# Attention of 32 heads: two pairs of score banks, probabilities turned in two halves, a ring of two PSUM banks

## The edit

The scores get two pairs of banks, used in turn by the block's parity, so scores of block b wait for the subtraction of block b-2, not of b-1. The turned probabilities get one bank in place of two: the transposes of a block are done in two halves, before and after the step's turn and projection, and each half is copied out by itself; on ScalarE the second copy stands behind the exponential and the projection's copy. The ring has two banks in place of three.

```diff
-        s_ps = ps("s", [P, 2, 2, HG2, S])
-        t_ps = ps("t", [P, 4, 2, P])
+        s_ps = [ps(f"s{b}", [P, 2, 2, HG2, S]) for b in range(2)]
+        t_ps = ps("t", [P, 2, 2, P])
         heads = ps("heads", [P, W])
-        ring = [ps(f"ring{b}", [P, W]) for b in range(3)]
+        ring = [ps(f"ring{b}", [P, W]) for b in range(2)]
...
-            return ring[at[key] % 3]
+            return ring[at[key] % 2]
...
-            i = at[key] - 3
+            i = at[key] - 2
             if i >= 0:
                 pe.wait_ge(act_out if by_act[i] else dve_out, count[order[i]])
...
             def score(b):
-                if b:
-                    pe.wait_ge(shifted, b)
+                if b >= 2:
+                    pe.wait_ge(shifted, b - 1)
...
-            def turn_probs(b):
-                if b:
-                    pe.wait_ge(pt_ready, b)
+            def turn_probs(b, h):
+                if b or h:
+                    pe.wait_ge(pt_ready, 2 * b + h)
                 pe.wait_ge(probs_ready, b + 1)
                 for jp in range(2):
-                    for gp in range(4):
-                        g = 2 * (gp % 2)
-                        last = nc.tensor.transpose(t_ps[:, gp, jp, :], sc[:, b % 3, gp // 2, jp, g:g + 2, :],
+                    for gp in range(2):
+                        last = nc.tensor.transpose(t_ps[:, gp, jp, :], sc[:, b % 3, h, jp, 2 * gp:2 * gp + 2, :],
                                                    env.ident[:])
                 last.then_inc(t_full, 1)
...
             for s in range(STEPS2):
                 if 2 <= s < B + 2:
-                    turn_probs(s - 2)
+                    turn_probs(s - 2, 0)
                 for t in turns.get(s, ()):
                     turn(t)
                 if s in project:
                     projection(project[s])
+                if 2 <= s < B + 2:
+                    turn_probs(s - 2, 1)
                 if s + 1 < B:
                     score(s + 1)
...
-            def probs_out(b):
-                act.wait_ge(t_full, b + 1)
-                nc.scalar.activation(pt[:, b % 2], t_ps[:], ACT.Copy).then_inc(pt_ready, 1)
+            def probs_out(b, h):
+                act.wait_ge(t_full, 2 * b + h + 1)
+                nc.scalar.activation(pt[:, b % 2, 2 * h:2 * h + 2], t_ps[:], ACT.Copy).then_inc(pt_ready, 1)
...
             for s in range(STEPS2):
                 if 2 <= s < B + 2:
-                    probs_out(s - 2)
+                    probs_out(s - 2, 0)
                 if s < B:
                     exponent(s)
...
                     elif project[s][0] == "q":
                         queries_out(project[s])
+                if 2 <= s < B + 2:
+                    probs_out(s - 2, 1)
```

More of the change, by code:

```diff
@@ L1924, in score @@
                 pe.wait_ge(k_block_ready, b + 1)
-                if b:
-                    pe.wait_ge(shifted, b)
+                if b >= 2:
+                    pe.wait_ge(shifted, b - 1)
                 for jp in range(2):
                     for h in range(2):
-                        last = nc.tensor.matmul(s_ps[:, h, jp], q[HALF[h], n % 2, b % NB2, 2 * jp:2 * jp + 2, :],
+                        last = nc.tensor.matmul(s_ps[b % 2][:, h, jp], q[HALF[h], n % 2, b % NB2, 2 * jp:2 * jp + 2, :],
                                                 k_block[HALF[h], b % 4], start=True, stop=True)
                 last.then_inc(s_full, 1)
-            def turn_probs(b):
-                if b:
-                    pe.wait_ge(pt_ready, b)
+            def turn_probs(b, h):
+                if b or h:
+                    pe.wait_ge(pt_ready, 2 * b + h)
                 pe.wait_ge(probs_ready, b + 1)
                 for jp in range(2):
-                    for gp in range(4):
-                        g = 2 * (gp % 2)
-                        last = nc.tensor.transpose(t_ps[:, gp, jp, :], sc[:, b % 3, gp // 2, jp, g:g + 2, :],
+                    for gp in range(2):
+                        last = nc.tensor.transpose(t_ps[:, gp, jp, :], sc[:, b % 3, h, jp, 2 * gp:2 * gp + 2, :],
                                                    env.ident[:])
@@ L1949, in mix @@
                     pe.wait_ge(y_ready, t)
-                pe.wait_ge(pt_ready, b + 1)
+                pe.wait_ge(pt_ready, 2 * b + 2)
                 for gp in range(4):
@@ L2110, in shift @@
                 dve.wait_ge(s_full, b + 1)
-                nc.vector.tensor_reduce(mx[:], flat(s_ps[:]), AX.X, ALU.max).then_inc(mx_done, 1)
+                nc.vector.tensor_reduce(mx[:], flat(s_ps[b % 2][:]), AX.X, ALU.max).then_inc(mx_done, 1)
                 dve.wait_ge(mx_done, b + 1)
                 if b >= 3:
-                    dve.wait_ge(t_full, b - 2)
-                nc.vector.tensor_tensor(flat(sc[:, b % 3]), flat(s_ps[:]), wide(mx), ALU.subtract).then_inc(shifted, 1)
+                    dve.wait_ge(t_full, 2 * b - 4)
+                nc.vector.tensor_tensor(flat(sc[:, b % 3]), flat(s_ps[b % 2][:]), wide(mx), ALU.subtract).then_inc(shifted, 1)
             def total(b):
```

## The program it belongs to

```python
Q = query @ Wq + bq; K = key @ Wk + bk; V = value @ Wv + bv
Q = Q.reshape(B, S, NUM_KV, GROUPS, HEAD_DIM).transpose(0, 2, 3, 1, 4)
K = K.reshape(B, S, NUM_KV, HEAD_DIM).transpose(0, 2, 1, 3)
V = V.reshape(B, S, NUM_KV, HEAD_DIM).transpose(0, 2, 1, 3)
scores = jnp.einsum('bhgqd,bhkd->bhgqk', Q, K) * scale
w = jax.nn.softmax(scores, axis=-1)
y = jnp.einsum('bhgqk,bhkd->bhgqd', w, V).transpose(0, 3, 1, 2, 4).reshape(B, S, EMBED)
...
x = x + tanh(g_xattn[2]) * (y @ Wo + bo)
```

## The kernel as it stood

| | us |
|---|---|
| time, median of 3 (lowest, highest) | 2603.06 (2601.56, 2605.46) |
| the profiled execution's own time | 2608.64 |
| its span | 2606.9 |
| TensorE busy in the span | 2328.9 (89%) |
| VectorE busy | 1853.8 (71%) |
| ScalarE busy | 1309.3 (50%) |
| GpSimd busy | 1113.3 (43%) |

### Its profile

The page is one execution under the profiler, slowest core; times in us unless marked ns, Lnnn a source line. Parts: engine busy times, 40 slices in busy tenths (PEclk is TensorE's granted clock), DMA queues, the critical chain, the costliest instruction groups (busy, mean ns, idle before and its releaser), DMA issues. The chain is left out here.

```text
span 2606.9 us, 42675 instructions
## 1 busy us (share of the span) xinstructions
PE 2328.9 (89%) x16496; PEld 1264.7 (49%) x16496; DVE 1853.8 (71%) x3026; ACT 1309.3 (50%) x2539; POOL 1113.3 (43%) x914
## 2 busy tenths in 40 slices
PE   5899999999999999789877997759898896899999
PEld 3455655555555555345444544324444444334444
DVE  6667676777676766567658996648888884887765
ACT  5444444444444444245533454547767673456665
POOL 5323242323242421122335442554665653466665
PEclk8899999999999999899988998879999998899999
DMA  5010101010101000200010001010000000210000
GB/s 196 15 41 1 42 1 42 1 42 2 42 1 42 1 33 1 68 25 17 9 64 9 5 1 31 1 47 17 17 25 17 17 13 2 85 61 17 17 17 17
DMA packets 27545, 71.92 MB, mean 28 GB/s; under 512 B 3218, under 2 KB 12050, under 8 KB 25548
## 3 DMA queue, kind: packets, MB, share of 16 engines
q1 hardware_dynamic: 27340, 69.14, 7.5%
HBM read 63.89 MB, written 4.19 MB: 26 GB/s over the span
## 5 line engine op out<-in xcount | busy, mean ns | idle before, releaser
L456 PE MATMUL a_ring<-a_w,a_ot 128*128 128x512 bf16 x1536 | 343.9, 381 | 0.0
L380 PE MATMUL a_ring<-x_high,a_w 128*128 128x512 bf16 x1024 | 317.4, 382 | 0.0
L3217 PE MATMUL f_ring<-f_xt,f_wgu 128*128 128x512 bf16 x896 | 234.5, 384 | 1.6 <-DVE f_part L3380 0.6
L3380 DVE SCALAR_TENSOR_TENSOR f_part<-f_ring,f_s_cols,f_part 128x512 f32<-128x512 f32 x224 | 167.9, 750 | 91.9 <-ACT f_part L3290 87.7
L300 POOL TENSOR_TENSOR a_q_r<-a_q_se,a_minus_half 128x16 f32<-128x16 f32 x32 | 92.8, 2901 | 326.2 <-DVE a_q_se L721 326.2
L456 PEld LDWEIGHTS a_ring<-a_w,a_ot 128*128 128x128 bf16 x1536 | 145.9, 98 | 174.5 <-issue 9.1
L3290 ACT ACTIVATE f_part<-f_ring,f_s_cols 128x512 f32<-128x512 f32 x224 | 153.3, 686 | 120.5 <-PE f_ring L3217 120.5
L3154 POOL TENSOR_TENSOR f_part<-f_part 128x512 f32<-128x512 f32 x112 | 159.6, 1425 | 120.4 <-DVE f_part L3380 120.4
L380 PE MATMUL a_ring<-x_low,a_w 128*128 128x512 bf16 x512 | 195.3, 381 | 0.0
L543 ACT ACTIVATE a_sc<-a_sc 128x1024 f32<-128x1024 f32 x32 | 33.8, 1057 | 317.3 <-DVE a_sc L666 317.3
L3230 PE MATMUL f_out<-f_wd,f_h 128*128 128x512 bf16 x672 | 181.6, 381 | 3.2 <-POOL f_h L3159 3.2
(11 more groups left out here) (390 smaller groups left out, 5537.1 us busy)
## 6 DMA issues: line engine op xcount, KB each, us to landing
staged<-in_w SPq DMA_DIRECT2D x7, 2560.0 KB, 8.9
staged<-in_f_w SPq DMA_DIRECT2D x14, 768.0 KB, 4.1
x_res<-in_x SPq DMA_DIRECT2D x4, 1024.0 KB, 13.5
e_c_f<-in_ctx SPq DMA_DIRECT2D x8, 512.0 KB, 3.6
last_rows_f<-in_ctx SPq DMA_DIRECT2D x16, 256.0 KB, 2.9
last_ct<-in_ctxT SPq DMA_DIRECT2D x16, 256.0 KB, 2.7
out_x<-x_res SPq DMA_DIRECT2D x16, 256.0 KB, 2.0
a_w<-in_ctxT SPq DMA_DIRECT2D x3, 1024.0 KB, 12.8
```

Of the source, the lines that this page charges most:

```text
L380: last = nc.tensor.matmul(out[:], wg[a][:, cols:cols + HD0], env.xt[b][:, c, (k % NS) * W:(k % NS + 1) * W], start=(c == 0 and i == 0), st ...
L456: last = nc.tensor.matmul(out[:], ot[a][:, h, t * P:(t + 1) * P], wg[b][:, WO0 + h * D:WO0 + (h + 1) * D], start=(h == 0 and i == 0), stop ...
L3217: last = nc.tensor.matmul(bank(key)[:], wgu[:, c, i, k * P:(k + 1) * P], xt[p][:, n % 2, k, :], start=(p == 0), stop=(p == 1))
L3380: nc.vector.scalar_tensor_tensor(acc, bank(key)[:], s_cols[:, s % C3, i, k:k + 1], acc, ALU.mult, ALU.add).then_inc(dve_out, 1)
```

## Measured

Change in run time: +1.5%.

| | before | after |
|---|---|---|
| time, median (lowest, highest), us | 2602.31 (2601.49, 2605.46) | 2641.56 (2641.03, 2642.97) |
| ratio, 95% interval | | 1.0147 (1.0134, 1.0161) |
| span of the profiled execution, us | 2606.9 | 2640.8 |
| first to last maximum over the scores, us | 1565.67 - 1363.64 = 202.03 | 1601.79 - 1361.70 = 240.09 |

The account below looks back on a forecast made before the run. The prediction took VectorE to bound the attention stage nearly everywhere. Its terms, 20 us for ten steps plus 3 for the first steps minus 4 regained, gave +19 us, so 2622 us, range 2607 to 2637.

Parts of the forecast that it names:

- VectorE sets the pace, and the ring of two delays the scores: Attention stage: VectorE bounds it nearly everywhere; with two ring banks projections await same-step releases, 2.4 us more in step 12.
- Behind the release the projection takes 2.75 us, so a stalled step takes 9.1 us, and ten such steps cost 20 us: Steps 3 to 7 and 11 to 15: step 12 takes 9.1 us against 6.68; 2 us each, 20 us.
- The first steps cost 3 us: First steps of the attention stage: turns and projections fill the ring closely, costing 3 us.
- The second pair of score banks gives about 4 us back: Attention stage: scores need not wait for the present block's PSUM read; about 4 us of idle VectorE time back.
- The smaller copies on ScalarE cost nothing, as it has room: ScalarE: the smaller copies cost nothing, since it has room.
- The scores stand behind the projection in TensorE's order, so a free bank for them doesn't help: TensorE's order: scores stay behind the step's projection; where VectorE waits, it is for late scores, not a free bank.
- The strongest way to a faster kernel, releases early enough to be hidden, at 2593 us: Attention stage: releases hidden, idle time before scores goes, about 10 us back, 2593 us; faster by over 0.2%: chance 0.07.

## Afterwards

### Why the prediction was right in direction and wrong in size

The change made the kernel 39.3 us slower (2602.31 to 2641.56). The forecast was 2622 us, 19 us slower, with 2637 us as the upper end of its range. A step is the time from one of VectorE's maxima over the scores to the next; in an even step TensorE also does an output product.

The main cause: with a ring of two PSUM banks, TensorE's projections in four even steps wait for a release that VectorE makes 4.45 us into the same step, the scores of the next block stand behind the projection, and VectorE waits for them (57.0 us in 21 waits ahead of its maxima, 17.8 in 8 before). The ring of two alone makes the kernel 18.8 us slower (2622.36 against 2603.56). The halves of the transposes alone cost 1.8 us. Together they cost 36.0 us (2639.55): TensorE then idles 3.39 us ahead of these projections and not 2.95, the clock granted to them falls, and they take 4.2 to 5.3 us and not 2.75. Filling the wait with matmuls that nobody reads brings 2.76 us back, so the idle time is what costs the clock there.

- *VectorE sets the pace, and the ring of two delays the scores.* Right for the delay in the even steps: in step 12 the release ended 4.45 us into the step, as forecast, and the projection began 0.05 us later. But TensorE had no room either. Before, it was busy for all 6.68 us of step 12 (VectorE for 6.61) and for all 7.12 of step 13 (VectorE for 6.86). In steps 5, 7, 13 and 15 of the changed kernel TensorE waits for no bank at all; it is busy for 8.56 of the 8.84 us of step 13 and sets the pace, as the output product of the late step before, which began 0.66 us ahead of this step, now begins inside it.
- *Behind the release the projection takes 2.75 us, so a stalled step takes 9.1 us, and ten such steps cost 20 us.* This step failed. The 2.75 us was read where TensorE had been busy without a break. Behind 3.39 us of idle time the projection took 4.43 us in step 12 (granted clock 0.59) and 5.30 us in step 4 (0.50, the 1.2 GHz level throughout). The steps took 10.48 and 11.73 us, and steps 3 to 7 and 11 to 15 together cost 15.92 + 12.25 = 28.2 us. With twelve matmuls that nobody reads filling the wait in five steps, the projection took 2.76 us again, and steps 4, 6, 12 and 14 took 8.81 us each. The ten steps then cost 10.12 + 8.90 = 19.0 us, near the 20 of the forecast. That is in part luck: the four even steps cost 9.7 us, the five odd ones from 5 on 6.9 with waits for a bank of at most 0.8 us, and step 3, whose wait was not filled, 2.4. The added matmuls made the kernel 11.6 us faster (2639.55 to 2627.99, with one pair of score banks); 7.8 us of that lie in the stage.
- *The first steps cost 3 us.* They cost 7.0: steps 0 and 2 are 2.65 and 4.36 us longer, and the ring alone shows 6.6 of it. Too small; turns and projections there wait up to 5.2 us for a bank.
- *The second pair of score banks gives about 4 us back.* It gives nothing: with one pair in place of two, every step is the same within 0.02 us. The 8.2 us that TensorE waited for the subtraction before are down to 0.4 with one pair as well, as the scores come later than the subtraction anyway.
- *The smaller copies on ScalarE cost nothing, as it has room.* Wrong by 3.6 us: room on ScalarE is not the point. In steps 23, 25, 27 and 29 no projection hides the copy between the halves, the scores stand behind it, and each step is 0.9 us longer, with the halves alone as well.
- *The scores stand behind the projection in TensorE's order, so a free bank for them doesn't help.* Right. With the scores moved ahead of the turn and the projection, the changed kernel takes 2615.6 us, 26 us less, and the maxima wait for no scores after the first. The projections of the even steps then wait at most 0.5 us and take 2.75 us, so the clock's part is in these 26 us too. How much the new order would bring the kernel before by itself is not shown. What remains is 12 us over before: VectorE waits 16.6 us for transposes and 14.5 us for output products, and TensorE 21.5 us for ScalarE's copies.
- *The strongest way to a faster kernel, releases early enough to be hidden, at 2593 us.* It did not occur; the release of step 12 came 4.45 us into the step.

In the stage's sum (first to last maximum): 28.2 + 7.0 + 3.6 - 0.8 (steps 16 to 22) + 0.05 (steps 8 to 10) = 38.06 us, against 20 + 3 - 4 = 19 forecast. So of the 19 us that were missed, about 8 lie in the ten steps whose projections the clock lengthened, 4 in the first steps, 4 in the gain that did not come, and 3.6 in the copies. What is open: of the 15 us by which ring and halves together exceed their sum, 8.2 show in the stage's steps, and filling the waits returns 7.8; the remainder is within what the rest of the span varies by between executions (2394.7 to 2404.9 us). Why the half of the transposes makes the difference between a clock that holds and one that falls is not shown.

### What to carry to other kernels

Here a bank given to a tile that was not what the consumer waited for bought nothing, and a bank taken from a ring turned releases of an earlier step into releases of the same step: list who releases the bank of two uses ago, and in which step, before taking it. When a change makes TensorE wait in the middle of a stage, price the matmuls behind the wait at the low clock as well, since the row that one reads in a dense stretch (2.75 us here) can be 5.30 us behind the wait. Two parts of a change that each look cheap (19 and 2 us) are to be run together before their costs are added.

### What the runs showed of the hardware that was not expected

Half of the transposes, about half a microsecond of work, changed how fast a projection behind a wait runs. With the ring of two alone the projections of steps 6, 12 and 14 took 2.76 us behind idle times of 2.95 and 2.96 us. With ring and halves (and one pair of score banks) they took 5.30, 4.42 and 4.22 us behind 3.39 us each. But the length of the wait alone does not settle it. With the ring alone, step 4 shows:

```profile
1402.67 4.33 PE L1888 MATMUL a_ring<-a_xt,a_w 128*128 128x512 bf16 x12 [2.95 <-DVE a_xt L2095]
```

And in step 3 the kernel before, and then the one with the halves alone, show:

```profile
1390.05 2.75 PE L1888 MATMUL a_ring<-a_xt,a_w 128*128 128x512 bf16 x12 [3.13 <-DVE a_xt L2095]
```

```profile
1385.18 4.35 PE L1888 MATMUL a_ring<-a_xt,a_w 128*128 128x512 bf16 x12 [3.04 <-DVE a_xt L2098]
```

The longer wait kept the clock (1.00 in the projection) and the shorter one lost it (0.62); the rows don't say why. During the wait of step 12 the changed kernel's granted clock still reads 1.00; it is the work after the wait that runs slowly. And adding 60 matmuls made a kernel 11.6 us faster.
